# A two-batch attention layer: tokens normalized in pairs, eight places for them, batch 1's tokens brought in beside batch 0's output product

## The diff under test

The normalized tokens get eight places, and tile t of them lies where tile t of `a_OTs` lies. Mean and variance are still taken by tile, but the root and its refinement are done for two tiles at once. In batch 0 four tiles have their statistics before the first pair is normalized. Batch 1's weights are issued ahead of the residual tiles of batch 0's product, and its token tile t - 1 is fetched once both halves of product tile t - 1 have been added; the sync engine waits for that before it goes on to the residual's next fetch and store. Beside the product VectorE takes the statistics of tiles 0 to 5 and normalizes tiles 0 to 3; tiles 4 to 7 are normalized behind it.

```diff
@@ -124,7 +124,8 @@
 
         dma = dict(xl=[sem(f"xl{t}") for t in range(NT)], wo=[sem(f"wo{k}") for k in range(4)],
                               xo=[sem(f"xo{k}") for k in range(4)], st=[sem(f"st{k}") for k in range(4)],
-                              fx=[sem(f"fx{k}") for k in range(4)], fw=[sem(f"fw{k}") for k in range(4)])
+                              fx=[sem(f"fx{k}") for k in range(4)], fw=[sem(f"fw{k}") for k in range(4)],
+                              xm=[sem(f"xm{k}") for k in range(4)])
 
         x_in = I["L0_attn_a_hidden_states"].rearrange("b s d -> (b s) d")
         out2 = out.rearrange("b s d -> (b s) d")
@@ -496,7 +497,7 @@
         a_COS, a_SIN = a_take(SEQ), a_take(SEQ)
         a_KCOS, a_KSIN = a_take(SEQ // 4), a_take(SEQ // 4)
         a_S = a_take(2, 9 * HG * P)
-        a_XL = a_S.rearrange("p s n -> p (s n)")[:, 0:4 * DM].rearrange("p (t n) -> p t n", t=4)
+        a_XL = a_S.rearrange("p s n -> p (s n)")[:, 0:NT * DM].rearrange("p (t n) -> p t n", t=NT)
         a_OTs = a_S.rearrange("p s n -> p (s n)")[:, 0:NG * SEQ].rearrange("p (t g n) -> p t g n", t=NT, g=NG)
         a_D = a_take(9 * HG * P)
         a_V = a_take(2, NT, HD)
@@ -543,7 +544,7 @@
             "tab", "x_norm", "ln_var", "s_full", "s_free", "st_full", "st_free", "pj_full", "pj_free", "t_new", "counted",
             "good", "u_ready", "nm_ready", "pv_full", "pv_free", "ot_ready", "stats", "pool", "high", "low_q", "low_k",
             "o_full", "o_free", "wo", "w", "chain")}
-        a.update(xl=dma["wo"], xo=dma["xo"], out=dma["st"], ot_in=dma["xl"], roped=[sem(f"A_roped{m}") for m in range(2)],
+        a.update(xl=dma["wo"] + dma["xm"], xo=dma["xo"], out=dma["st"], ot_in=dma["xl"], roped=[sem(f"A_roped{m}") for m in range(2)],
                  ot_st=[sem(f"A_otst{k}") for k in range(2)])
         NK = 4 * BATCH * NG
         a_S_ring = bank[:, 0:4, :].rearrange("p (s c) n -> p s (c n)", s=2)
@@ -616,9 +617,7 @@
                 sp.dma_start(c, d).then_inc(a["tab"], 16)
 
             def x_tile(b, t):
-                if t >= 4:
-                    sp.wait_ge(a["st_full"], AT_ST["x", b, t - 4, 1] + 1)
-                sp.dma_start(a_XL[:, t % 4, :], x_in[b * SEQ + t * P:b * SEQ + t * P + P, :]).then_inc(a["xl"][t % 4], 16)
+                sp.dma_start(a_XL[:, t, :], x_in[b * SEQ + t * P:b * SEQ + t * P + P, :]).then_inc(a["xl"][t], 16)
 
             def weights(it):
                 if it:
@@ -632,13 +631,12 @@
                     sp.dma_start(ot_d[K // 4 % NG][:, i * P:i * P + P], a_OTst[:, K % 2, j, :]).then_inc(a["ot_st"][K % 2], 16)
 
             for b in range(BATCH):
-                if b:
-                    sp.wait_ge(a["o_full"], 16 * b)
-                for t in range(4):
-                    x_tile(b, t)
-                weights(b * NG)
-                for t in range(4, NT):
-                    x_tile(b, t)
+                if b == 0:
+                    for t in range(4):
+                        x_tile(0, t)
+                    weights(0)
+                    for t in range(4, NT):
+                        x_tile(0, t)
                 weights(b * NG + 1)
                 for it in range(b * NG, b * NG + NG):
                     for b4 in range(4):
@@ -661,7 +659,12 @@
                 sp.wait_ge(a["pv_full"], last + 1)
                 if b + 1 == BATCH:
                     ffn_prefetch(sp, F1)
+                if b + 1 < BATCH:
+                    weights((b + 1) * NG)
                 for t in range(NT + 4):
+                    if 1 <= t <= NT and b + 1 < BATCH:
+                        sp.wait_ge(a["o_free"], 2 * t)
+                        x_tile(b + 1, t - 1)
                     if t >= 4:
                         u = t - 4
                         sp.wait_ge(a["o_free"], 2 * (b * NT + u + 1))
@@ -692,7 +695,7 @@
                     key = ("x", b, t, k)
                     st_acquire(key)
                     for c in range(4):
-                        ins = pe.transpose(st_slot(key)[:, c * P:c * P + P], a_XL[:, t % 4, (4 * k + c) * P:(4 * k + c + 1) * P],
+                        ins = pe.transpose(st_slot(key)[:, c * P:c * P + P], a_XL[:, t, (4 * k + c) * P:(4 * k + c + 1) * P],
                                            ident[:, :])
                     ins.then_inc(a["st_full"], 1)
 
@@ -959,23 +962,27 @@
                 ch.reached(dve)
 
             def stats(b, t):
-                dve.wait_ge(a["xl"][t % 4], 16 * (2 * b + t // 4 + 1))
-                x = a_XL[:, t % 4, :]
+                dve.wait_ge(a["xl"][t], 16 * (b + 1))
+                x = a_XL[:, t, :]
                 ch.mark(dve.bn_stats(a_st[:, 0, :], x[:, 0:512]))
                 step(dve.bn_stats(a_st[:, 1, :], x[:, 512:1024]))
                 step(dve.bn_aggr(a_mean[:, t, :], a_st))
-                dve.tensor_scalar(a_ve[:, t:t + 1], a_mean[:, t, 1:2], LN_EPS, None, ALU.add).then_inc(a["ln_var"], 1)
-
-            def norm(b, t):
-                r, tt, ve = a_r[:, t:t + 1], a_lt[:, t % 4:t % 4 + 1], a_ve[:, t:t + 1]
-                dve.wait_ge(a["pool"], POOL_AT["ln", b, t] + 1)
-                step(dve.reciprocal(r, a_lsd[:, t:t + 1]))
+                if t % 2:
+                    dve.tensor_scalar(a_ve[:, t - 1:t + 1], a_mean[:, t - 1:t + 1, 1], LN_EPS, None,
+                                      ALU.add).then_inc(a["ln_var"], 1)
+
+            def norms(b, g):
+                pair = slice(2 * g, 2 * g + 2)
+                r, tt, ve = a_r[:, pair], a_lt[:, 0:2], a_ve[:, pair]
+                dve.wait_ge(a["pool"], POOL_AT["ln", b, g] + 1)
+                step(dve.reciprocal(r, a_lsd[:, pair]))
                 step(dve.tensor_tensor(tt, ve, r, ALU.mult))
                 step(dve.tensor_tensor(tt, tt, r, ALU.mult))
                 step(dve.tensor_scalar(tt, tt, -0.5, 1.5, ALU.mult, ALU.add))
                 step(dve.tensor_tensor(r, r, tt, ALU.mult))
-                x = a_XL[:, t % 4, :]
-                dve.tensor_scalar(x, x, a_mean[:, t, 0:1], r, ALU.subtract, ALU.mult).then_inc(a["x_norm"], 1)
+                for t in (2 * g, 2 * g + 1):
+                    x = a_XL[:, t, :]
+                    dve.tensor_scalar(x, x, a_mean[:, t, 0:1], a_r[:, t:t + 1], ALU.subtract, ALU.mult).then_inc(a["x_norm"], 1)
 
             def rope(it, m):
                 x, sh = ((a_NX, a_SH), (a_KX, a_KSH))[m]
@@ -1156,11 +1163,19 @@
             dve.wait_ge(a["tab"], 80)
             for b in range(BATCH):
                 K0, K1 = 4 * NG * b, 4 * NG * (b + 1)
-                stats(b, 0)
-                for t in range(NT):
-                    if t + 1 < NT:
-                        stats(b, t + 1)
-                    norm(b, t)
+                if b == 0:
+                    stats(0, 0)
+                    stats(0, 1)
+                    for g in range(NT // 2):
+                        if 2 * g + 2 < NT:
+                            stats(0, 2 * g + 2)
+                            stats(0, 2 * g + 3)
+                        norms(0, g)
+                else:
+                    stats(b, 6)
+                    norms(b, 2)
+                    stats(b, 7)
+                    norms(b, 3)
                 for m in range(2):
                     rope(b * NG, m)
                     low_halves(b * NG, m)
@@ -1218,6 +1233,11 @@
                         dve.tensor_tensor(x, x, bank[:, n % 2, :], ALU.add).then_inc(a["o_free"], 1)
                     if b + 1 == BATCH:
                         ffn_stats(dve, F1, f_ch[0], t)
+                    if b + 1 < BATCH:
+                        if t >= 2:
+                            stats(b + 1, t - 2)
+                        if t in (4, 6):
+                            norms(b + 1, t // 2 - 2)
 
         def counted_before(K):
             return 4 * sum(len(columns(k)) for k in range(K))
@@ -1225,7 +1245,7 @@
 
         POOL_LIST = [("which", 0)]
         for bb in range(BATCH):
-            POOL_LIST += [("ln", bb, t) for t in range(NT)]
+            POOL_LIST += [("ln", bb, g) for g in range(NT // 2)]
             POOL_LIST += [("high", bb * NG, m, n) for m in range(2) for n in range(2 * HG)] + [("sd", 4 * NG * bb)]
             for K in range(4 * NG * bb, 4 * NG * (bb + 1)):
                 more = K // 4 % NG + 1 < NG
@@ -1265,10 +1285,11 @@
 
             pool.tensor_copy(a_KS[96:97, :, :], ones[96:97, 0:1].unsqueeze(2).to_broadcast([1, 2, SEQ])).then_inc(a["pool"], 1)
             for b in range(BATCH):
-                for t in range(NT):
-                    pool.wait_ge(a["ln_var"], b * NT + t + 1)
-                    in_turn(("ln", b, t))
-                    pool.tensor_tensor(a_lsd[:, t:t + 1], a_ve[:, t:t + 1], half, ALU.pow).then_inc(a["pool"], 1)
+                for g in range(NT // 2):
+                    pair = slice(2 * g, 2 * g + 2)
+                    pool.wait_ge(a["ln_var"], b * NT // 2 + g + 1)
+                    in_turn(("ln", b, g))
```

(5 more changed lines are left out.)

## What the kernel has to compute

```python
x = hidden_states                                   # (2, 1024, 1024) f32
x = x + attn_a(layernorm(x), Wq, Wk, Wv, Wo)        # <- the change acts here
x = x + ffn(layernorm(x), ...)
x = x + attn_b(layernorm(x), ...)
x = x + ffn(layernorm(x), ...)

def layernorm(x, eps=1e-5):
    m = mean(x, -1, keepdims=True); v = var(x, -1, keepdims=True)
    return (x - m) / sqrt(v + eps)

def attn_a(h, Wq, Wk, Wv, Wo):      # 32 query heads of 32, 8 key heads, rotary, causal
    q, k, v = heads(h @ Wq.T), repeat(heads(h @ Wk.T)), repeat(heads(h @ Wv.T))
    draft = rope(q) @ rope(k).T                     # + causal mask
    keep = top_k(draft, 128)                        # per row
    return softmax(draft / sqrt(32) + mask(keep)) @ v, merged, @ Wo.T
```

## Baseline

| | us |
|---|---|
| median of three runs | 6182.64 |
| the profiled execution | 6182.54 |
| its span in the trace | 6180.7 |
| TensorE busy | 4604.0 (74%) |
| VectorE busy | 4086.3 (66%) |
| ScalarE busy | 2494.2 (40%) |
| GpSimd busy | 983.9 (16%) |

### One profiled run, no edit

The page is one execution under the profiler, slowest core; times in us unless marked ns, Lnnn a source line. Parts: engine busy times, 40 slices in busy tenths (PEclk is TensorE's granted clock), DMA queues, the critical chain, the costliest instruction groups (busy, mean ns, idle before and its releaser), DMA issues. The chain is left out here.

```text
span 6180.7 us, 77390 instructions
## 1 busy us (share of the span) xinstructions
PE 4604.0 (74%) x28836; PEld 2597.3 (42%) x28836; DVE 4086.3 (66%) x9293; ACT 2494.2 (40%) x5579; POOL 983.9 (16%) x725
## 2 busy tenths in 40 slices
PE   5615676666585666776665799589997989997898
PEld 2303343333333333333333354355563455554354
DVE  5989888898816888888897122576664366664123
ACT  3614666666604666666666000123332023333000
POOL 1101100111001111101110000333431234421000
PEclk7656666666696666666666899699999989998999
DMA  1000000000030000000000400200003100003201
GB/s 48 8 1 9 9 9 4 9 9 4 32 100 22 9 9 9 10 7 7 9 4 33 162 11 23 90 14 28 23 20 105 49 24 23 21 23 105 101 0 55
DMA packets 99582, 190.60 MB, mean 31 GB/s; under 512 B 8690, under 2 KB 58482, under 8 KB 98164
## 3 DMA queue, kind: packets, MB, share of 16 engines
q1 hardware_dynamic: 99188, 185.49, 8.6%
HBM read 135.13 MB, written 50.33 MB: 30 GB/s over the span
## 5 line engine op out<-in xcount | busy, mean ns | idle before, releaser
L918 ACT ACTIVATE junk<-a_arena 128x1024 bf16<-128x1024 f32 (+6 forms) x1792 | 1458.2, 815 | 385.2 <-DVE a_arena L1070 350.4
L742 PE MATMUL bank<-KS,QS 96*128 96x512 f32 (+2 forms) x704 | 344.1, 572 | 538.7 <-DVE a_arena L1010 264.1
L784 PE MATMUL bank<-QS,KS 97*128 97x512 f32 x576 | 404.3, 702 | 294.8 <-ACT a_arena L926 294.8
L1799 DVE TENSOR_REDUCE b_arena<-bank 128x1 f32<-128x512 f32 (+3 forms) x768 | 408.1, 555 | 316.0 <-PE bank L1490 179.8
L926 ACT ACTIVATE a_arena<-bank 128x512 f32<-128x512 f32 x576 | 327.4, 591 | 606.0 <-PE bank L789 518.1
L1686 ACT ACTIVATE b_arena<-bank 128x512 f32<-128x512 f32 (+3 forms) x768 | 339.6, 491 | 511.1 <-PE bank L1518 267.3
L1264 POOL TENSOR_TENSOR a_arena<-a_arena,halves 128x4 f32<-128x4 f32 (+1 forms) x64 | 118.3, 1848 | 2499.1 <-DVE a_arena L1028 2499.1
L809 PE MATMUL bank<-a_arena 128*32 128x128 f32 x4608 | 335.9, 404 | 239.4 <-DVE a_arena L1152 237.1
L1881 POOL CAST QK_B<-b_arena 32x1024 fp32r<-32x1024 f32 x256 | 418.2, 1634 | 558.7 <-DVE b_arena L1782 523.9
L241 PE MATMUL bank<-f_all 128*128 128x512 f32 x1024 | 483.4, 594 | 0.0
L1010 DVE TENSOR_SCALAR_CACHE_REDUCE a_arena<-bank 128x1024 f32<-128x1024 f32 (+6 forms) x448 | 356.5, 823 | 112.1 <-PE bank L743 82.5
(11 more groups left out here) (231 smaller groups left out, 8645.7 us busy)
## 6 DMA issues: line engine op xcount, KB each, us to landing
b_arena<-in_b_w SPq DMA_DIRECT2D x48, 512.0 KB, 3.2
a_arena<-n_L_attn_a_hidden_states SPq DMA_DIRECT2D x32, 512.0 KB, 3.7
f_all<-x SPq DMA_DIRECT2D x32, 512.0 KB, 12.2
b_arena<-x SPq DMA_DIRECT2D x32, 512.0 KB, 4.3
f_all<-in_f_w SPq DMA_DIRECT2D x8, 1184.0 KB, 10.6
a_arena<-in_a_wq SPq DMA_DIRECT2D x16, 512.0 KB, 3.5
ot<-a_arena SPq DMA_DIRECT2D x128, 64.0 KB, 1.7
a_arena<-in_a_wo SPq DMA_DIRECT2D x16, 512.0 KB, 7.2
```

The lines of the kernel that those rows point to most:

```text
L742: pe.matmul(dst[:, c:c + w], q, keys[:, c:c + w], start=True, stop=(c + w < n))
L784: pe.matmul(dst.rearrange("p (h n) -> p h n", h=HG), a_KS[0:97, par, kt * P:kt * P + P], a_QS[0:97, par, :, i * P:i * P + P], start=True, ...
L918: act.activation(a_junk[:, m % 2, 0:n], a_S[:, K % 2, where], ACT.Sign, bias=a_t[:, K % 2, k, x:x + 1], scale=-1.0, accum_out=a_acc[:, K % ...
L1799: dve.tensor_reduce(mxp[:, p, x:x + 1], S_bank[:, n % 2, 0:w], mybir.AxisListType.X, ALU.max).then_inc(q["s_free"], 1)
```

## Expected

The prediction took transposing to bound the stretch behind batch 0's product. Its terms, -20.5 (projection start), +1 (weights ahead of the residual) and -1 (batch 0's start), gave about -20 us: 6162.5 us, range 6157 to 6170.

## Timing with the edit

Change in run time: -0.39%.

| | before | after |
|---|---|---|
| median of six runs each, us | 6184.65 | 6161.0 |
| lowest to highest, us | 6182.03 to 6189.06 | 6158.84 to 6163.51 |
| profiled execution, us | 6182.54 | 6160.97 |
| its span, us | 6180.7 | 6159.1 |

The ratio is 0.9961, with a 95% interval of 0.9948 to 0.9974: 23.65 us less by the medians, 21.6 us by the spans of the two traces.

A forecast was written before the change was run, and what follows sets the result against it.

The forecast's parts named there:

- The main cause: Behind batch 0's product: removing the 6.5 us fetch wait and moving most normalizing beside the product starts the projection near 1859, not 1879.6.
- What then bounds is the transposing: Behind batch 0's product: two tiles take 3.82 us, so eight need about 15.3 us, the last copy some 0.8 more.
- about 10 had been estimated: VectorE behind the last addition: about 10 us for remaining statistics and two pairs of norms, tile 7 ready just before its turn.
- The saving up to the projection: Batch 1's first projection: would start near 1859 instead of 1879.6, 20.5 us saved.
- Batch 0's start: Up to batch 0's first projection: pairs spare four refinements, first transpose nearly 3 us later; the stretch shortens by about 1 us.
- since transposing then limits it: Batch 0's stretch from 10.31 to 39.95 us: transposing sets its end, so it shortens by only about 1 us.
- The weights ahead of the residual: First addition of batch 0's product: transfer delayed 3 to 4 us, of which about 1 us reaches TensorE.
- The chained store and fetch: Residual fetches in batch 0's product, behind additions and later a store: no stall expected, given a second bank and 6.8 us slack.
- the way to end slower that the prediction named: Residual's store and fetch over 13 us a tile, last four stall 6 to 9 us; kernel about 6195; slower by over 0.2%: 0.02.

## Afterwards

### Why the time came out near the prediction, and which steps of it did not hold

The kernel went from 6184.65 to 6161.0 us, ratio 0.9961 (0.9948 to 0.9974). Predicted was 6162.5 us, in a range of 6157 to 6170, which is about 20 us less than the 6182.64 us known then; the medians say 23.65 us less and the two traces 21.6.

**The main cause held: batch 1's fetch and normalizing left the stretch in which TensorE had nothing else to do.** From the end of batch 0's product to the start of batch 1's first projection it took 36.88 us before and 14.40 us after. Taken apart by kernels that each add one part to the one above, in us:

| | product's end to projection | to its second half | median of the kernel |
|---|---|---|---|
| before | 36.88 | 44.66 | 6184.65; 6186.27 beside the next two |
| pairs and eight places only | 33.75 | 41.53 | 6178.03 |
| and tokens and weights fetched beside batch 0's product | 27.96 | 35.74 | 6173.17 |
| and six tiles' statistics, four tiles' norms beside it (the change) | 14.40 | 24.61 | 6161.0 |

The pairs with their eight places give 3.13 us, the early fetch 5.79, and the work beside the product 13.56, of which 2.43 are lost again in the projection's first half. The last part is the largest: most of the gain comes from VectorE doing batch 1's statistics and norms in its idle time beside the product. The whole times agree within their scatter: 8.24 us for the pairs in both batches, 4.86 for the fetch and 10.55 for the work beside the product.

**"What then bounds is the transposing", 15.3 us for eight tiles: this step was wrong.** The prediction had TensorE transpose all eight tiles behind the product without a pause, each normalized just in time. It took 1.91 us a tile from a stretch of the kernel before where the granted clock was 0.50 (1.2 GHz). Straight behind the product the clock was 1.00 (2.4 GHz) and a tile followed the other every 1.39 us, so that transposing caught up with VectorE, and TensorE stood idle for 2.49 us before the seventh tile. VectorE bounds the last pair: the last norm ended 10.6 us after the last addition, where about 10 had been estimated. The saving up to the projection was 22.48 us, not 20.5, so a cost by tile that was too high and a pause that was left out partly cancelled.

**Missed altogether: the clock takes part of it back.** The prediction had no term for it. Behind the idle 2.49 us the seventh tile still ran at a granted clock of 1.00; during the eighth it fell to 0.50, and the projection's first half took 9.54 us instead of 7.10. With that idle time filled by extra products on constants the clock stayed at 1.00 and it took 7.11 us, so the cause lies in what TensorE did ahead of the projection, and not in the stores of the residual or the projection's freshly written operand. Whether the pause does it alone, or only among transposes as short as these, is not shown. In the kernel without the work beside the product the same happened behind a pause of 1.91 us, one tile at 1.00 and the next at 0.50, but the clock was back at 1.00 before the projection, which took 7.10 us: what such a pause costs depends on what stands behind it, and 2.4 us is the cost in one profiled run. The Trainium skill tells of such a fall in "TensorE: Matmul & The Clock Gate", section "HAM oscillation — how this bites in real kernels": waits between bursts of matmuls, longer ones than this, let the engine fall to half its clock, and the next burst starts slow. The trace agrees in that, with 1.00 before the pause and 0.50 at the start of the projection.

**Batch 0's start: 1 us was predicted, 2.83 measured** (first projection at 39.95, then 37.12 us). The direction was right, though the first transpose starts 3.3 us later (15.50, then 18.78): VectorE's part became shorter by 4.0 us, as the last scaling ended at 37.04 and now at 33.11 us, and what follows the last scaling up to the projection grew by only 1.1 (2.91, then 4.01 us). So the prediction's step here, "since transposing then limits it", failed: the end of VectorE's scaling still set the start of the projection, and transposing made up most of its later start.

**The weights ahead of the residual: 1 us was set down, none was paid in the profiled run.** Batch 1's weights are now fetched ahead of the residual that the first addition needs. That addition came 15.70 us after the product's start, 13.73 before, so the delay was 2.0 us where 3 to 4 were taken, and the product took 113.17 and 113.12 us. It is not free for certain: in the kernel with the extra products, whose product began quicker (granted clock 0.64 between 1727 and 1731 us, where it began at 1727.03 us, against 0.50 between 1728.4 and 1732 us in the changed kernel, where it began at 1728.42 us), TensorE waited 1.18 us for that addition.

**The chained store and fetch stalls nothing**, as forecast. The sync engine now issues a residual's fetch only behind the wait for the previous tile's additions, and from the fifth tile on behind a store as well; the way to end slower that the prediction named had TensorE stall for it by 6 to 9 us at each of the last four tiles. VectorE waited up to 7.50 us for the residual at the last four tiles, but TensorE's next half does not need that bank yet; the product was not longer.

**What lies within the scatter.** Batch 0's attention, the same code in all five traces, took between 1689.67 and 1691.76 us from first projection to product; the product took 113.12 and 113.17 us in the two kernels compared, but 111.49 us in the kernel with the pairs only, where the granted clock was 0.61 between 1727.4 and 1731 us and not 0.50; all from the second half of batch 1's projection on took between 4292.90 and 4301.59 us. So parts of 3 us are told apart by the traces' stretches, and not by the medians. The nearness of the sum to the forecast hides errors that partly cancel: in the traces -22.5 and +2.4 us in batch 1 where -20.5 stood, -2.8 where -1 stood, 0 where +1 stood, and +1.2 in stretches whose code did not change, where nothing stood.

### What to carry to other kernels

Where a serial kernel changes from one batch to the next, measure the stretch in which the bounding engine cannot start, and ask which idle time ahead of it another engine could use: here VectorE had 6.11 us free between additions, and using it was worth 13.56 us (11.13 after what the clock took back), more than the early fetch and the shared small operations together (8.92). Read the durations of what remains at the clock that will be granted there, not at the one of the old stretch. Then look at what a short new wait does to the heavy work behind it: behind 2.49 us of idle time the projection's first half took 2.4 us longer.

### What the runs showed of the hardware that was not expected

- A pause of 2.49 us between transposes, with small matmuls on both sides, was followed by a fall of the granted clock to 0.50, which rose again only within the heavy matmuls of the projection's first half; with the pause filled by heavy matmuls there was no fall. The fall came one tile after the pause, and did so behind a pause of 1.91 us in another kernel too.
- In the changed kernel the first two tiles of batch 0 took 1.94 us each for eight transposes and the next two 3.77 us together, although the clock column reads 1.00 there; only the fifth took 1.10 us. In the kernel before, a tile took 1.97 us where the column reads 0.50. So the first durations look like those of the 0.50 level, and at this kernel's very start the column is not to be trusted over them.
- Five f32 products of 128x512 show as ten records and 4.46 us, 0.89 us each, at a granted clock of 1.00.
